# Mamba layers: both dt products at state 9, evacuations and norm moved by a state, softplus behind dBu of state 13

## The chip, the cores and the metric

The kernel runs on one core of one Trainium2 chip. The metric is the time of the whole kernel on the device in microseconds (us). The engines of the core are TensorE (PE in the rows; its weight loads are PEld), VectorE (DVE), ScalarE (ACT), GpSimd (POOL) and SyncE (SP, which only issues transfers here). They run side by side and wait for one another by semaphores.

## What is computed

A chain of four networks over 16 batches. Only the first is touched by the change: a mamba model of 4 layers over 320 tokens (64 of context ahead of 256) with 256 inner channels and 16 states. After it come three networks of attention and feed-forward stages. The part of a mamba layer that matters:

```python
xi = silu(conv(xi))
dt, Bm, Cm = split(xi @ xp_w.T)
dt = softplus(dt @ dtp_w.T + dtp_b)
dA = exp(dt[..., None] * A)                      # decay of 16 states
dBu = dt[..., None] * Bm * xi[..., None]
h = dA * h + dBu                                 # scan over the tokens, per state
y = sum over the states of h * C
y = (y + xi * Dp) * silu(z)                      # gate
x = x + y @ op_w.T
```

## The kernel before

Channels lie on the 128 partitions, in two halves side by side; tokens lie along the free dimension. A step n is one batch of one layer, so there are 64 steps (n from 0 to 63), 16 for each layer. In the last layer the 64 context tokens are left out of all that follows the scan, so products and sums there have 512 elements a partition in place of 640.

In a step, the 16 states go through a pipeline of four engines. For each state i:

- **GpSimd** makes dbu(i) = dtx * B(i) (`make_dbu`, L550) into a ring of four buffers; dbu(i) waits for scan i-4.
- **ScalarE** makes decay(i) = exp(A(i) * dt) into one of two pairs of PSUM banks (`decay`, L382), which product i-2 (or scan i-2) must have left.
- **VectorE** scans (L466), then multiplies by C(i) (`cmul`, L474) into a ring of four SBUF buffers. For states 1, 4, 7 and 10 (`BY_POOL`) the scan writes to SBUF and GpSimd makes the product instead (`multiply`, L558).
- **TensorE** adds the products up with a matmul against the identity (`y_mm`, L242, four matmul records for each state).

Between the states, each engine does work for the next steps. Its place is written by hand: a table in each engine's program (`before(n)` for TensorE, ahead of y_mm(i); `beside(n)` for ScalarE, behind decay(i+1); `amid(n)` for VectorE, between scan i and product i) maps a state to what is done there. The parts that the change and the prediction speak of:

- Norm of step n+2: ScalarE squares (L315), TensorE averages (`ms`, L187), ScalarE makes the reciprocal root with Ln and Exp (`norm`, L319 and L321), VectorE multiplies (`normed`, L444) behind scan 5, and TensorE starts the convolution `xi_mm` (L202) ahead of y_mm(6).
- For step n+2, ahead of y_mm(9), TensorE makes B and C (`bc_mm`, L211) in bank F[0] and the first half of dt (`dt_mm`, L221) in F[1]; the second half of dt goes into F[0], so it waits until `bc_ev` (ScalarE, L341) has taken B and C out. `spread` (ScalarE, L348 and L349: Abs and Relu) takes each half of dt out, `decay_of_dt` (L354) makes u = exp(-|x|), `squares` (L365) squares u with four shifts, and `lead` (L369) scales the first.
- Softplus of step n+1: VectorE's `log1p` behind scan 9 is three instructions (L454) with both inputs in SBUF: the first reads two squares (in the rows `ratio<-sqr`), two more read a square and the running product (`ratio<-sqr,ratio`). GpSimd's `softplus` has three parts, lp = u * ratio (L529, it waits for the last ratio), dt = lp + mx (L533), dtx = dt * xi (L537). The first decay of step n+1 needs dt, the first dbu needs dtx.
- Behind scan 0 of step n, VectorE's `gate` (L482) of step n-1 waits for y_mm(15) of that step; products wait for nothing of it, but stand behind it.
- Once in each of the layers 0, 1 and 2, at its fifth step (n = 4, 20, 36), the next layer's weights are prepared: `conv_weights` on GpSimd behind dbu 7 (L541), `wdt_mm` on TensorE ahead of state 9 (L192), `layer_vectors` and `wdt_ev` on ScalarE at state 9 (L301 to L310); bc_mm of step n+2 waits for wdt_ev.
- SP writes B and C to scratch (L164) and reads them back, broadcast, in four chunks each (L168 and L173), each chunk when its last reader in the step before is done.

GpSimd's order in a step, before: dbu 0 to 3, product 1, dbu 4 to 6, product 4, dbu 7 to 9, product 7, dbu 10, 11, lp, dbu 12, product 10, dt, dbu 13, dtx, dbu 14, 15.

Of the kernel before, what the change touches and what calls it, by code (L numbers as in the profile page):

```python
# [42 lines left out]
NQ = len(LOG1P)  # L43
# [9 lines left out]
def mamba(nc, sb, ps, sem, dram, hT, ident, ones_mean, eps, scratch):  # L53
# [4 lines left out]
    STEPS = LAYERS * NB  # L58
# [78 lines left out]
    with nc.Block() as block:  # L137
# [45 lines left out]
        def _(pe):  # L183
# [22 lines left out]
            def bc_mm(n):  # L206
                pe.wait_ge(s["silu"], n * 2 + 2)
                if n >= 2 and new_layer(n - 2):
                    pe.wait_ge(s["wdt"], (new_layer(n - 2) + 1) * 2)
                for i in range(HALF):  # L210
                    mm = pe.matmul(F[0][:2 * NS, :TOK], xpbc[layer(n) % 2][:, i, :], xi[n % 2][:, i, :],  # L211
                                   start=(i == 0), stop=(i == HALF - 1))
                mm.then_inc(s["bc_mm"], 1)

            def dt_mm(n, h):
                if h == 0:
                    pe.wait_ge(s["silu"], n * 2 + 2)
                else:
                    pe.wait_ge(s["bcf"], n + 1)
                for i in range(HALF):  # L220
                    mm = pe.matmul(F[1 - h][:, :TOK], wdt[layer(n) % 2][:, i, h * P:(h + 1) * P], xi[n % 2][:, i, :],  # L221
                                   start=(i == 0), stop=(i == HALF - 1))
                mm.then_inc(s["dt_mm"], 1)
# [33 lines left out]
            def before(n):  # L257

                more, far = n + 1 < STEPS, n + 2 < STEPS
                return {  # L260
                    0: lambda: (z_mm(n + 1, 0) if more else None, z_mm(n + 1, 1) if more else None, dx_mm(n)),
                    3: lambda: ms(n + 2) if far else None,
                    4: lambda: out_mm(n - 1) if n else None,
                    6: lambda: xi_mm(n + 2, 0) if far else None,
                    7: lambda: xi_mm(n + 2, 1) if far else None,
                    9: lambda: (bc_mm(n + 2), dt_mm(n + 2, 0)) if far else None,
                    11: lambda: dt_mm(n + 2, 1) if far else None,
                }

            wdt_mm(0)  # L270
# [23 lines left out]
        def _(act):  # L294
# [22 lines left out]
            def norm(n):  # L317
                act.wait_ge(s["ms_mm"], n + 1)
                a(lnv[:], F[0][:, :TOK], ACT.Ln, bias=eps[:, 0:1]).then_inc(s["lnv"], 1)  # L319
                act.wait_ge(s["lnv"], n + 1)  # L320
                a(F[0][:, :TOK], lnv[:], ACT.Exp, scale=-0.5).then_inc(s["rstd"], 1)  # L321
# [16 lines left out]
            def bc_ev(n):  # L338
                act.wait_ge(s["bc_mm"], n + 1)
                after(act, s["bcw"], 16 * (n - 1))  # L340
                a(bcf[n % 2][:], F[0][:2 * NS, :TOK], ACT.Copy).then_inc(s["bcf"], 1)  # L341

            def spread(n, h):
                if h == 0:
                    after(act, s["dt"], n - 1)
                act.wait_ge(s["dt_mm"], n * 2 + (h + 1))
                bias = vec[layer(n) % 2][:, V_DTB + h:V_DTB + h + 1]
                a(ab[:, h, :], F[1 - h][:, :TOK], ACT.Abs, bias=bias).then_inc(s["spread"], 1)  # L348
                a(mx[n % 2][:, h, :], F[1 - h][:, :TOK], ACT.Relu, bias=bias).then_inc(s["spread"], 1)  # L349
# [11 lines left out]
            def squares(n, which):  # L361
                act.wait_ge(s["u"], n + 1)
                after(act, s["ratio"], n * (NQ - 1))
                for i in which:
                    a(sqr[i][:], u[n % 2][:], ACT.Square, bias=shifts[:, i:i + 1]).then_inc(s["sqr"], 1)  # L365

            def lead(n):
                act.wait_ge(s["sqr"], n * NQ + NQ)
                a(sqr[0][:], sqr[0][:], ACT.Identity, bias=shifts[:, NQ:NQ + 1], scale=LOG1P_LEAD).then_inc(s["lead"], 1)  # L369

            def decay(n, i):
# [13 lines left out]
            def beside(n):  # L385

                more, far = n + 1 < STEPS, n + 2 < STEPS
                return {
                    0: lambda: square(n + 2) if far else None,
                    1: lambda: copy_z(n + 1, 0) if more else None,  # L390
                    2: lambda: copy_z(n + 1, 1) if more else None,
                    3: lambda: norm(n + 2) if far else None,
                    4: lambda: squares(n + 1, (1,)) if more else None,
                    5: lambda: squares(n + 1, (2,)) if more else None,
                    6: lambda: squares(n + 1, (3,)) if more else None,
                    7: lambda: lead(n + 1) if more else None,
                    8: lambda: silus(n + 2 if far else None, n + 1) if more else None,
                    10: lambda: bc_ev(n + 2) if far else None,
                    11: lambda: spread(n + 2, 0) if far else None,
                    12: lambda: spread(n + 2, 1) if far else None,  # L400
                    13: lambda: decay_of_dt(n + 2) if far else None,
                    14: lambda: squares(n + 2, (0,)) if far else None,
                }

            nc.scalar.preload_act_table_set("natural_log_exp_and_others")
# [18 lines left out]
            for n in range(STEPS):  # L424
                todo = beside(n)
                for i in range(NS):
                    if i + 1 < NS:
                        decay(n, i + 1)
                    elif n + 1 < STEPS:
                        decay(n + 1, 0)  # L430
                    if i in todo:
                        todo[i]()
                    if i == 9 and new_layer(n):
                        layer_vectors(new_layer(n))
                        wdt_ev(new_layer(n))

        @block.vector
        def _(dve):
# [85 lines left out]
        @block.gpsimd  # L524
        def _(gp):
            def softplus(n, part):
                if part == 0:
                    gp.wait_ge(s["ratio"], (n + 1) * (NQ - 1))
                    gp.tensor_tensor(lp[:], u[n % 2][:], ratio[:], ALU.mult).then_inc(s["lp"], 1)  # L529
                elif part == 1:  # L530
                    after(gp, s["dA"], (n - 1) * NS)
                    gp.wait_ge(s["lp"], n + 1)
                    gp.tensor_tensor(dt[n % 2][:], lp[:], mx[n % 2][:], ALU.add).then_inc(s["dt"], 1)  # L533
                else:
                    after(gp, s["dbu"], (n - 1) * NS)
                    gp.wait_ge(s["dt"], n + 1)
                    gp.tensor_tensor(dtx[n % 2][:], dt[n % 2][:], xi[n % 2][:], ALU.mult).then_inc(s["dtx"], 1)  # L537

            def conv_weights(l):
                gp.wait_ge(s["wts"], (l + 1) * 16 * W_DMAS)  # L540
                gp.tensor_tensor(wconv[l % 2][:], cwb[:], bcast(wi[l % 2][:, 0:HALF * P], 1, TAPS),  # L541
                                 ALU.mult).then_inc(s["wconv"], 1)

            def make_dbu(n, i):
                if i == 0:
                    gp.wait_ge(s["dtx"], n + 1)
                if i % CHUNK == 0:
                    gp.wait_ge(bl[i // CHUNK], 16 * (n + 1))
                after(gp, s["scan"], n * NS + i - RING + 1)
                gp.tensor_tensor(DBUH[i % RING][:, :, :TOK], dtx[n % 2][:], bcast(Bb[i // CHUNK][:, i % CHUNK, :], 1, HALF),  # L550
                                 ALU.mult).then_inc(s["dbu"], 1)

            def multiply(n, i):
                gp.wait_ge(cl[i // CHUNK], 16 * (n + 1))
                gp.wait_ge(s["scan"], n * NS + (i + 1))
                t = used(n)
                h = STH[i % RING][:, :, t:TOK]
                gp.tensor_tensor(h, h, bcast(Cb[i // CHUNK][:, i % CHUNK, t:], 1, HALF), ALU.mult).then_inc(s["pmul"], 1)  # L558

            for i in range(RING):  # L560
                gp.memset(dbu[i][:, TOK:UNIT], 0.0).then_inc(s["zeros"], 1)
            gp.wait_ge(s["zeros"], 3 + RING)
            conv_weights(0)
            for part in range(3):
                softplus(0, part)
            for n in range(STEPS):
                for i in range(NS):
                    make_dbu(n, i)
                    if i - 2 in BY_POOL:
                        multiply(n, i - 2)  # L570
                    if 11 <= i < 14 and n + 1 < STEPS:
                        softplus(n + 1, i - 11)
                    if i == 7 and new_layer(n):
                        conv_weights(new_layer(n))

# [1141 lines left out]
```

## Time and profile before

| | |
|---|---|
| median of 3 runs | 4833.95 us (4833.05 to 4834.81) |
| the profiled execution's own time | 4835.54 us |
| its span, first to last instruction | 4833.8 us |
| mean granted TensorE clock, share of full | 0.951 |
| busy: PE, DVE, ACT, POOL | 4234.3, 3557.1, 3080.5, 2954.8 us |
| the 64 mamba steps | about 68 us to 2650 us of the span |

A row of a timeline has the start, the length (from the first start to the last end where several instructions are merged, with xN), the engine, the line, the operation and its tiles; in brackets at the end is the idle time of the engine before it and what ended it. Such idle time counts for the whole kernel only where nothing else is later still.

### The profile page before, as it was taken

Reading aid. Unit: us, or ns where it says so; the run is one execution under the profiler, and the core shown is the slowest. Engines: PE = TensorE matmul, PEld = TensorE weight load, DVE = VectorE, ACT = ScalarE, POOL = GpSimd, SP = SyncE. Lnnn points to the kernel's source line nnn. Section 1 sums busy time; section 2 is a strip of 40 time slices with the busy share of each in tenths; the row PEclk is TensorE's granted clock in tenths of the full one; section 3 lists DMA queues with packets and bytes.
Section 4 is the critical chain, followed back from the end, with each engine's and each line's share of the span. In section 5 each row is a group of like instructions: output and inputs, shape, how many; then the busy total and the mean of one; then the engine's idle time right before and its main releaser. Section 6 shows DMA issues by size and latency. Waiting matters only on the chain. (4 is left out here: it accounts for less than half of the span.)

```text
span 4833.8 us, 60981 instructions
## 1 busy us (share of the span) xinstructions
PE 4234.3 (88%) x18792; PEld 2778.4 (57%) x18792; DVE 3557.1 (74%) x4593; ACT 3080.5 (64%) x6924; POOL 2954.8 (61%) x2190
## 2 busy tenths in 40 slices
PE   6888888888888888877776999999999999999998
PEld 3455445554455555555554666777766467777664
DVE  4999999999999999999998565555556355555563
ACT  5666666666666666677775556666655366666553
POOL 4888888888888888888887233444423044444230
PEclk8999999999999999999998999999999999999999
DMA  4333333333343333333332000000000000000000
GB/s 145 134 131 127 130 127 137 129 132 132 127 139 131 132 127 127 131 143 136 133 138 92 18 0 16 1 1 1 1 7 0 18 16 1 1 1 1 7 0 18
DMA packets 88520, 361.81 MB, mean 75 GB/s; under 512 B 11424, under 2 KB 18496, under 8 KB 88224
## 3 DMA queue, kind: packets, MB, share of 16 engines
q1 hardware_dynamic: 88224, 358.23, 20.8%
q8 instruction: 141, 2.31, 0.2%
q14 instruction: 155, 1.27, 0.1%
HBM read 353.47 MB, written 4.72 MB: 74 GB/s over the span
## 5 line engine op out<-in xcount | busy, mean ns | idle before, releaser
L242 PE MATMUL banks<-st,ident 128*128 128x320 f32 (+1 forms) x4096 | 1333.9, 462 | 485.1 <-POOL st L558 268.1
L550 POOL TENSOR_TENSOR dbu<-dtx,Bb 128x640 f32<-128x640 f32 x1024 | 1555.0, 1548 | 0.2
L242 PEld LDWEIGHTS banks<-st,ident 128*128 128x128 f32 x4096 | 785.7, 202 | 976.2 <-DVE st L474 379.6
L382 ACT ACTIVATE banks<-dt,aneg 128x320 f32<-128x320 f32 x2048 | 1000.4, 521 | 524.2 <-DVE st L474 512.1
L466 DVE TENSOR_TENSOR_SCAN banks<-banks,dbu 128x641 f32<-128x641 f32 x768 | 1143.4, 1489 | 146.0 <-POOL dbu L550 86.2
L1260 POOL TENSOR_TENSOR pb_s<-pb_s,rc_s 128x512 f32<-128x512 f32 x512 | 521.3, 1039 | 703.1 <-DVE rc_s L1222 703.1
L474 DVE TENSOR_TENSOR st<-banks,Cb 128x640 f32<-128x640 f32 (+1 forms) x768 | 606.4, 790 | 57.8 <-DVE banks L466 0.5
L1217 DVE TENSOR_REDUCE nmx_s<-banks 128x2 f32<-128x512 f32 x512 | 317.8, 682 | 348.7 <-PE banks L1049 348.7
L1174 ACT ACTIVATE pb_s<-banks,nmx_s 128x256 f32<-128x256 f32 x1024 | 469.4, 484 | 112.7 <-DVE nmx_s L1217 112.7
L558 POOL TENSOR_TENSOR st<-st,Cb 128x640 f32<-128x640 f32 (+1 forms) x256 | 376.3, 1470 | 226.4 <-DVE st L466 225.0
L1228 DVE COPY pT_s<-banks 128x512 f32<-128x512 f32 x512 | 341.3, 676 | 183.7 <-PE banks L1063 183.5
L938 POOL TENSOR_TENSOR pb_x<-pb_x,rc_x 128x1024 f32<-128x1024 f32 x96 | 182.5, 1901 | 373.6 <-DVE rc_x L885 373.6
L466 DVE TENSOR_TENSOR_SCAN st<-banks,dbu 128x641 f32<-128x641 f32 x256 | 379.7, 1483 | 0.0
L202 PE MATMUL banks<-hn,wconv 128*128 128x320 f32 x1024 | 301.8, 438 | 3.5 <-DVE hn L444 3.5
L1025 PE MATMUL banks<-hn_s,weights 128*128 128x256 f32 x1024 | 258.7, 396 | 4.4 <-ACT hn_s L1151 4.4
L1049 PE MATMUL banks<-QK_s 64*128 64x256 f32 x2048 | 257.1, 391 | 0.0
L1063 PE MATMUL banks<-ident,pb_s 128*128 128x128 f32 x2048 | 247.1, 273 | 3.1 <-ACT pb_s L1174 2.3
L1077 PE MATMUL banks<-pT_s,V_s 128*64 128x256 f32 x2048 | 249.3, 385 | 0.0
L202 PEld LDWEIGHTS banks<-hn,wconv 128*128 128x128 f32 x1024 | 196.8, 192 | 86.2 <-DVE hn L444 5.3
L1063 PEld LDWEIGHTS banks<-ident,pb_s 128*128 128x128 f32 x2048 | 231.2, 141 | 19.4 <-issue 4.3
L1049 PEld LDWEIGHTS banks<-QK_s 64*128 64x128 f32 x2048 | 188.2, 187 | 68.3 <-issue 48.6
L1025 PEld LDWEIGHTS banks<-hn_s,weights 128*128 128x128 f32 x1024 | 186.1, 192 | 67.9 <-issue 47.2
(147 smaller groups left out, 6367.3 us busy)
## 6 DMA issues: line engine op xcount, KB each, us to landing
Bb<-scratch SPq DMA_DIRECT2D x256, 640.0 KB, 3.8
Cb<-scratch SPq DMA_DIRECT2D x256, 640.0 KB, 3.8
scratch<-bcf SPq DMA_DIRECT2D x64, 40.0 KB, 3.4
hT<-in_xT SPq DMA_DIRECT2D x1, 2048.0 KB, 9.0
cwb<-in_cw SPq DMA_DIRECT2D x8, 256.0 KB
out_xT<-hT SPq DMA_DIRECT2D x8, 256.0 KB, 2.1
wi<-in_wi SPq DMA_DIRECT2D x4, 256.0 KB
weights<-in_L_qT SPq DMA_DIRECT2D x1, 512.0 KB, 4.0
```

The source lines that it names most:

```text
L202: mm = pe.matmul(F[h][:, :TOK], wconv[layer(n) % 2][:, k, h * P:(h + 1) * P], hn[:, k:k + TOK], start=(k == 0), stop=(k == TAPS - 1))
L242: mm = pe.matmul(PY[:, h, used(n):TOK], ident[:], STH[i % RING][:, h, used(n):TOK], start=False, stop=(i == NS - 1))
L382: e = a(DAH[i % 2][:, h, :TOK], dt[n % 2][:, h, :], ACT.Exp, scale=aneg[layer(n) % 2][:, h, i:i + 1])
L466: v.tensor_tensor_scan(h, x, dbu[i % RING][:, :UNIT + TOK], 0.0, ALU.mult, ALU.add).then_inc(s["scan"], 1)
L474: v.tensor_tensor(STH[i % RING][:, :, t:TOK], DAH[i % 2][:, :, t:TOK], bcast(Cb[i // CHUNK][:, i % CHUNK, t:], 1, HALF), ALU.mult).then_in ...
L550: gp.tensor_tensor(DBUH[i % RING][:, :, :TOK], dtx[n % 2][:], bcast(Bb[i // CHUNK][:, i % CHUNK, :], 1, HALF), ALU.mult).then_inc(s["dbu"], 1)
L558: gp.tensor_tensor(h, h, bcast(Cb[i // CHUNK][:, i % CHUNK, t:], 1, HALF), ALU.mult).then_inc(s["pmul"], 1)
L1025: mm = pe.matmul(W[i][:, k * SEQ:(k + 1) * SEQ], w[x][:, p * P:(p + 1) * P], hn[n % 2][:], start=True, stop=True)
L1049: mm = pe.matmul(S[2 * i + e][:, t * SEQ:(t + 1) * SEQ], qk[at, 0, t * P:(t + 1) * P], qk[at, 1, :], start=True, stop=True)
L1063: mm = pe.transpose(S[h][:, k * SEQ + t * P:k * SEQ + (t + 1) * P], pb[g % 2][h][:, t, k * P:(k + 1) * P], ident[:])
L1174: a(pb[g % 2][h][:, t, :], S[h][:, t * SEQ:(t + 1) * SEQ], ACT.Exp, bias=nmx[g % 2][h][:, t:t + 1], accum_out=sm[g % 2][h][:, t:t + 1]).th ...
L1260: gp.tensor_tensor(x, x, bcast(rc[g % 2][h][:], 2, SEQ), ALU.mult).then_inc(s["pn"], 1)
```

## The change

Four engines' orders are edited; no instruction is added or removed.

- TensorE: the second half of dt moves from ahead of y_mm(11) to ahead of y_mm(9), behind the first half.
- ScalarE: norm moves from state 3 to state 4 and squares 1 from state 4 to state 3; bc_ev, both spreads, decay_of_dt and square 0 each move a state forward (from 10 to 14 to 9 to 13); in the steps that prepare a layer, layer_vectors and wdt_ev now come ahead of what the table has at state 9. `lead` waits only for the square that it reads.
- GpSimd: the order from dbu 11 on becomes dbu 12, 13, lp, product 10, dt, dbu 14, dtx, dbu 15.

```diff
--- before.py
+++ after.py
@@ -263,8 +263,7 @@
                     4: lambda: out_mm(n - 1) if n else None,
                     6: lambda: xi_mm(n + 2, 0) if far else None,
                     7: lambda: xi_mm(n + 2, 1) if far else None,
-                    9: lambda: (bc_mm(n + 2), dt_mm(n + 2, 0)) if far else None,
-                    11: lambda: dt_mm(n + 2, 1) if far else None,
+                    9: lambda: (bc_mm(n + 2), dt_mm(n + 2, 0), dt_mm(n + 2, 1)) if far else None,
                 }
 
             wdt_mm(0)
@@ -365,7 +364,7 @@
                     a(sqr[i][:], u[n % 2][:], ACT.Square, bias=shifts[:, i:i + 1]).then_inc(s["sqr"], 1)
 
             def lead(n):
-                act.wait_ge(s["sqr"], n * NQ + NQ)
+                act.wait_ge(s["sqr"], n * NQ + 1)
                 a(sqr[0][:], sqr[0][:], ACT.Identity, bias=shifts[:, NQ:NQ + 1], scale=LOG1P_LEAD).then_inc(s["lead"], 1)
 
             def decay(n, i):
@@ -389,17 +388,17 @@
                     0: lambda: square(n + 2) if far else None,
                     1: lambda: copy_z(n + 1, 0) if more else None,
                     2: lambda: copy_z(n + 1, 1) if more else None,
-                    3: lambda: norm(n + 2) if far else None,
-                    4: lambda: squares(n + 1, (1,)) if more else None,
+                    3: lambda: squares(n + 1, (1,)) if more else None,
+                    4: lambda: norm(n + 2) if far else None,
                     5: lambda: squares(n + 1, (2,)) if more else None,
                     6: lambda: squares(n + 1, (3,)) if more else None,
                     7: lambda: lead(n + 1) if more else None,
                     8: lambda: silus(n + 2 if far else None, n + 1) if more else None,
-                    10: lambda: bc_ev(n + 2) if far else None,
-                    11: lambda: spread(n + 2, 0) if far else None,
-                    12: lambda: spread(n + 2, 1) if far else None,
-                    13: lambda: decay_of_dt(n + 2) if far else None,
-                    14: lambda: squares(n + 2, (0,)) if far else None,
+                    9: lambda: bc_ev(n + 2) if far else None,
+                    10: lambda: spread(n + 2, 0) if far else None,
+                    11: lambda: spread(n + 2, 1) if far else None,
+                    12: lambda: decay_of_dt(n + 2) if far else None,
+                    13: lambda: squares(n + 2, (0,)) if far else None,
                 }
 
             nc.scalar.preload_act_table_set("natural_log_exp_and_others")
@@ -428,11 +427,11 @@
                         decay(n, i + 1)
                     elif n + 1 < STEPS:
                         decay(n + 1, 0)
-                    if i in todo:
-                        todo[i]()
                     if i == 9 and new_layer(n):
                         layer_vectors(new_layer(n))
                         wdt_ev(new_layer(n))
+                    if i in todo:
+                        todo[i]()
 
         @block.vector
         def _(dve):
@@ -563,13 +562,24 @@
             conv_weights(0)
             for part in range(3):
                 softplus(0, part)
+            def beside(n):
+
+                more = n + 1 < STEPS
+                return {
+                    3: lambda: multiply(n, 1),
+                    6: lambda: multiply(n, 4),
+                    9: lambda: multiply(n, 7),
+                    13: lambda: (softplus(n + 1, 0) if more else None, multiply(n, 10),
+                                 softplus(n + 1, 1) if more else None),
+                    14: lambda: softplus(n + 1, 2) if more else None,
+                }
+
             for n in range(STEPS):
+                todo = beside(n)
                 for i in range(NS):
                     make_dbu(n, i)
-                    if i - 2 in BY_POOL:
-                        multiply(n, i - 2)
-                    if 11 <= i < 14 and n + 1 < STEPS:
-                        softplus(n + 1, i - 11)
+                    if i in todo:
+                        todo[i]()
                     if i == 7 and new_layer(n):
                         conv_weights(new_layer(n))
```

## Rows read from the trace of the kernel before

**Rows 1.** Windows view: stretch, each engine's busy time, TensorE clock; layers 0-2, layer 3.
```profile
68.00:2034.30 1966.30, 1620.46 (x5084) 982.89 (x5084) 1783.71 (x1630) 1346.45 (x2563) 1668.56 (x1106) 0.93 0.37 130
2034.30:2650.00 615.70, 469.90 (x1640) 324.43 (x1640) 559.69 (x541) 425.80 (x813) 529.01 (x363) 0.91 0.36 130
```

**Rows 2.** Waits view, 100 to 2700 us: total us, times, longest.
```profile
ACT ab L348 <- PE banks L221: 190.5, 65, 3.9
...
DVE banks L466 <- POOL dbu L550: 83.0, 105, 1.0
...
DVE banks L466 <- ACT banks L382: 44.8, 82, 1.1
DVE yz L482 <- PE banks L242: 42.6, 43, 1.9
```

**Rows 3.** Timeline of VectorE, steps 22 and 23: start, length, instruction, idle time before.
```profile
1003.85 1.50 DVE L466 TENSOR_TENSOR_SCAN banks<-banks,dbu 128x641 f32<-128x641 f32 x1 [0.88 <-POOL dbu L550]
...
1006.85 1.50 DVE L466 TENSOR_TENSOR_SCAN banks<-banks,dbu 128x641 f32<-128x641 f32 x1 [0.58 <-POOL dbu L550]
...
1008.46 0.83 DVE L474 TENSOR_TENSOR st<-banks,Cb 128x640 f32<-128x640 f32 x1
1009.20 1.49 DVE L466 TENSOR_TENSOR_SCAN banks<-banks,dbu 128x641 f32<-128x641 f32 x1
...
1022.67 1.50 DVE L466 TENSOR_TENSOR_SCAN banks<-banks,dbu 128x641 f32<-128x641 f32 x1 [0.61 <-ACT banks L382]
```

**Rows 4.** Timeline of ScalarE, the same step.
```profile
1020.74 0.53 ACT L319 ACTIVATE lnv<-banks,eps 128x320 f32<-128x320 f32 x1 [1.39 <-PE banks L187]
...
1021.68 0.96 ACT L382 ACTIVATE banks<-dt,aneg 128x320 f32<-128x320 f32 x2
...
1037.10 0.98 ACT L382 ACTIVATE banks<-dt,aneg 128x320 f32<-128x320 f32 x2 [1.44 <-DVE st L474]
```

**Rows 5.** Timeline of SP's queue, the same step.
```profile
1012.61 0.32 SPq L164 DMA_DIRECT2D scratch<-bcf  x1
```

**Rows 6.** Timeline of GpSimd, the same step.
```profile
1029.40 1.54 POOL L558 TENSOR_TENSOR st<-st,Cb 128x640 f32<-128x640 f32 x1 [1.14 <-DVE st L466]
1030.89 3.04 POOL L550 TENSOR_TENSOR dbu<-dtx,Bb 128x640 f32<-128x640 f32 x2
1036.41 1.55 POOL L529 TENSOR_TENSOR lp<-u,ratio 128x640 f32<-128x640 f32 x1 [2.48 <-DVE ratio L454]
```

**Rows 7.** Timeline of VectorE, the same step, log1p.
```profile
1032.91 1.70 DVE L454 SCALAR_TENSOR_TENSOR ratio<-sqr 128x640 f32<-128x640 f32 x1
1034.65 1.69 DVE L454 SCALAR_TENSOR_TENSOR ratio<-sqr,ratio 128x640 f32<-128x640 f32 x2
```

**Rows 8.** Timeline of both engines in step 4, log1p.
```profile
253.31 3.63 POOL L550 TENSOR_TENSOR dbu<-dtx,Bb 128x640 f32<-128x640 f32 x2
...
254.24 1.31 DVE L454 SCALAR_TENSOR_TENSOR ratio<-sqr 128x640 f32<-128x640 f32 x1
...
255.59 2.90 DVE L454 SCALAR_TENSOR_TENSOR ratio<-sqr,ratio 128x640 f32<-128x640 f32 x2
```

**Rows 9.** The line of log1p: count, ns min/median/max.
```profile
L454 DVE SCALAR_TENSOR_TENSOR ratio<-sqr,ratio x128: 824/825/2043, 50.1 to 2597.1; 128x640 f32<-128x640 f32 x128
```

**Rows 10.** Timeline of TensorE and VectorE at three gates (steps 22, 23, 51).
```profile
1011.67 1.34 PE L242 MATMUL banks<-st,ident 128*128 128x320 f32 x4 [0.99 <-DVE st L474]
...
1013.05 0.82 DVE L482 TENSOR_TENSOR yz<-banks,sz 128x640 f32<-128x640 f32 x1
...
1049.52 1.34 PE L242 MATMUL banks<-st,ident 128*128 128x320 f32 x4 [1.18 <-DVE st L474]
...
1051.85 2.50 PE L242 MATMUL banks<-st,ident 128*128 128x320 f32 x4 [0.99 <-DVE st L474]
...
1054.39 0.82 DVE L482 TENSOR_TENSOR yz<-banks,sz 128x640 f32<-128x640 f32 x1 [1.19 <-PE banks L242]
...
2190.82 0.69 DVE L482 TENSOR_TENSOR yz<-banks,sz 128x512 f32<-128x512 f32 x1 [0.76 <-PE banks L242]
```

## The prediction

> **What bounds the kernel now.** I read first the windows view by stage [rows 1]: the four mamba layers take 1966.3 us for the first three and 615.7 us for the fourth. VectorE is busy 1783.7 and 559.7 us of them, ScalarE and GpSimd less, so VectorE sets the pace; what follows, to 4833.8 us, holds nothing that the change touches and stays as it is. Then the waits of VectorE [rows 2]: it waits 83.0 us for GpSimd's dbu, 44.8 us for ScalarE's decay and 42.6 us for TensorE's sum ahead of the gate. Then one step, the end of step 22 and the middle of 23, in order of time [rows 3]. In a step VectorE stands three times ahead of a scan: 0.61 us at state 5 (for ScalarE), 0.88 us at state 13 (for GpSimd), 0.58 us at state 14 (for GpSimd here, in other steps for ScalarE's decay). Without a wait an instruction starts 0.09 us before the one ahead ends (scan at 1009.20, product until 1009.29), so a removed wait is worth 0.09 more than it shows: 0.70 + 0.97 + 0.67 = 2.33 us a step.
>
> **Part 1, norm a state later (ScalarE).** The wait at state 5 comes from Ln, which stands ahead of decay 5 and waits 1.39 us for the mean square [rows 4]. The change puts squares 1, which waits for nothing late, there, and Ln and Exp (1020.74 to 1021.68, 0.94 us) behind decay 5. Decay 5 can start when product 3 ends, at about 1020.7 (scan 4, which begins as product 3 ends, runs 1.49 until 1022.67 - 0.61 = 1022.06), is done about 1021.7, and scan 5 may begin at 1021.98. The moved pair then ends about 1022.7; its reader, the normalisation behind scan 5, starts at 1023.4, and decay 6, now behind it, ends 1023.7, against 1024.6 for scan 6. So the wait goes and nothing takes its place; the nearest reader has 0.7 us to spare.
>
> **Part 2, both dt products at state 9 (TensorE), evacuations a state sooner (ScalarE).** The second dt product needs the bank that B and C leave, so TensorE now stands for bc_ev with y_mm(9), and what follows it, queued behind. Bc_ev follows decay 10 at once, 1.4 us ahead of decay 11 [rows 4]; the product is done about 1 us after y_mm(9) could have started. Product 13 of VectorE, some 8 us later, is the first to need y_mm(9): free. ScalarE's 190.5 us of waiting for that product ahead of Abs [rows 2] go, and decays 13 and 14 come early. The two Abs/Relu pairs, Exp and square 0 each lie a state sooner in gaps where ScalarE waits for VectorE. SP only finds bcf ready some 3 us sooner; its write to scratch leaves at 1012.61 [rows 5], long behind either, held by the loads of the step before, and no load follows from it sooner. In the three steps that prepare a layer, wdt's evacuation now stands ahead of bc_ev; decay 11 waits for VectorE meanwhile. The relaxed wait of lead frees nothing: the squares are ahead of it on the same engine. Cost of this part 0.
>
> **Part 3, dbu 12 and 13 ahead of softplus (GpSimd).** Before, GpSimd runs dbu 10 and 11 and stands 2.48 us for the last ratio, then needs softplus, dbu 12, product 10 and softplus again before dbu 13 [rows 6]. Now dbu 12 and 13 come where it stood. From the last ratio's end R, softplus 0 runs R + 0.1 to 1.6; product 10 must wait for scan 10, which starts at R + 0.65, so it runs R + 2.3 to 3.8; softplus 1 to 5.3; dbu 14 to 6.85, softplus 2 to 8.4, dbu 15 to 9.9. Scan 14 is 8.4 us behind scan 10 without waits (four scans, three products, at the spacings of the step), at R + 9.05, scan 15 at R + 11.4: dbu 14 and 15 are ready 2.2 and 1.5 us early. So both waits go. Bought with what? The work in the hole is no longer alone.
>
> **The price: ratio.** log1p is three instructions with both inputs in SBUF. In the ordinary step the first one starts 1.02 us before dbu 11 ends and takes 1.70 us; the two behind it run while GpSimd waits, 1.69 us together, 0.83 each [rows 6, 7]. In step 4, GpSimd is later by the conv weights and has dbu 10 and 11 back to back under the first two ratios [rows 8]: the first takes 1.31 us, ending 0.68 us after dbu 10; dbu 11 is stretched to 2.13 us; the second ratio takes 2.90 - 0.83 - 0.03 = 2.04 us and ends 0.68 us after dbu 11. The longest of the 128 is 2.04, the median 0.83 [rows 9]; the three layer steps, 4, 20 and 36, each have one of that length. The changed order makes this picture in every step: dbu 11, 12, 13 without a pause. Ratio 1 ends as now; dbu 12 (2.13) ends about 1.4 us after it; ratio 2 takes 2.04; dbu 13 is stretched likewise, ratio 3 takes 2.04. That is 2 x 1.22 = 2.43 us more on VectorE a step. Where GpSimd meets ratio 1 doesn't move: product 7 waits for scan 7 both before and after [rows 6].
>
> A rule of the Trainium skill, "SBUF — State Buffer", section "Who interferes with whom", reads this so: a VectorE instruction with two SBUF inputs and a GpSimd one that reads SBUF exclude each other, and the later one is fully blocked until the first ends. The trace agrees in kind (1.70 and 2.04 against 0.83); taken to the letter, with a whole dbu of 1.54 ahead of each ratio, it would give 2.37 us a ratio and 0.33 x 123 = 41 us more than my sum.
>
> **Sum.** Gain: [rows 2] have 83.0 + 44.8 = 127.8 us of waits at scans, 187 of them, so 127.8 + 187 x 0.09 = 145. Cost: 126 ratios of the second kind lie inside the steps, 3 are paid already, 123 x 1.22 = 150. In the three layer steps the first ratio meets dbu 10 0.7 us sooner: 3 x 0.6 = 2. Together +7 us: the stalls are exchanged for slower ratios.
>
> **The gate.** It waits for y_mm(15). In one kind of step TensorE's clock is at its upper level (2.4 GHz), the four matmuls take 1.34 us and no wait is left; in the other it is at 1.2 GHz, they take 2.50 us and the gate waits 1.19 us [rows 10]. TensorE had stood 0.99 us ahead of y_mm(15) in both, and longer, 1.18 us, ahead of y_mm(14) in the second. After the change both gaps are 0.99, with product 14 no longer late. No row shows this spacing. Bounds: no step waits (-43 us), or every one does, 48 x 1.19 + 16 x 0.76 (the fourth layer, narrower) = 69, +26. I take the present share, a little lower because one gap shrinks: -3. Sum +4.
>
> The profiled execution took 4835.5 us, 1.7 more than its span of 4833.8; the median of the runs is 4833.95, 1.6 below it. The difference of 4 us goes on the median: **4838 us**.
>
> **Rivals.**
> - *No exclusion for the later ratios* (VectorE gets through both times): only the stalls go, 4834 - 145 - 3 = 4686. For it: [rows 7], where two ratios run at 0.83, but with GpSimd idle. Against it: all three cases with GpSimd busy. 0.07.
> - *One of the two is spared*, as dbu 13 might come too late to be ahead of ratio 3: 4838 - 75 = 4763. Against: dbu 11 followed its predecessor at once in [rows 8]. 0.07.
> - *The clock stays up at the gate*: 4834 + 7 - 43 = 4798. 0.10.
> - *Slower: the clock is low at y_mm(15) in every step*, as TensorE now works in short pieces with equal gaps from state 12 on. 4834 + 7 + 26 = 4867. It decides early: the time leaves "same" where the gate's waits pass 46 us, 0.71 us a step, as against 0.66 now (42.6 over 64). 0.10.
> - *Slower: each ratio waits for the whole dbu*, 2.37 us: 4838 + 41 = 4879. Against: 2.04 three times. 0.04.
> - *The change doesn't do what it says*: a scan 13 still waits, because ring buffers or scan 9 hold dbu 13. Scan 9 ends 1033.0, dbu 13 would start after 1035; I give it nothing of its own.
> - My forecast, stalls and ratios cancelling: 0.62.
>
> **How the numbers follow.** About 0.2% (10 us) is what a measurement of this kernel tells from no change: 4824 to 4844 is "same". The forecast's 0.62 divides into 0.52 same, 0.08 slower and 0.02 faster, since the sum is a difference of 150 and 145 and the gate can take either sign. Faster: 0.02 + 0.07 + 0.07 + 0.10 = 0.26. Slower: 0.08 + 0.10 + 0.04 = 0.22. The range 4798 to 4868 holds the forecast and the two clock cases, 0.82.
>
> **What would show it.** Right: the scans' waits near zero at states 5, 13, 14; ratio<-sqr,ratio at a mean near 2.04 (0.85 now), dbu's mean up by some 0.07 us; GpSimd's wait for ratio down from 2.48 to about 0.8 us (dbu 13 ends 0.68 ahead of the last ratio); steps again near 41 us in the first three layers; ScalarE's wait ahead of Abs gone. Wrong: ratios at 0.83 (then some 4690), a new wait of a scan for dbu 14 or 15, or a gate that waits never or always.

## The result, and the profile after

The changed kernel takes 4825.72 us (median of 20 runs, 4820.7 to 4832.98), the kernel before 4833.65 us (20 runs, 4830.13 to 4836.71): a ratio of 0.9984, 95% interval [0.9978, 0.9991]. That is 8 us or 0.16% faster, where 4 us slower had been forecast. The step that failed is one term of the sum, the gate's; the rest of the sum held. The diff edits the orders of three engines, TensorE, ScalarE and GpSimd; VectorE's is untouched, so log1p stays behind scan 9 and it is GpSimd's work that comes to lie beside it.

The waits view of the changed kernel over the same stretch as [rows 2] (total us, times, longest):

```profile
POOL lp L528 <- DVE ratio L453: 44.8, 59, 0.8
...
DVE yz L481 <- PE banks L242: 29.3, 35, 1.2
...
DVE banks L465 <- POOL dbu L549: 1.9, 3, 0.6
```

The scans' waits, 83.0 + 44.8 us before, are 1.9 us. ScalarE's 190.5 us ahead of Abs [rows 2] are 1.1 us, in two waits. GpSimd still waits for the last ratio, 44.8 us in 59 waits, 0.76 each. The price stands in the groups of VectorE's instructions:

```profile
L465 DVE TENSOR_TENSOR_SCAN banks<-banks,dbu 128x641 f32<-128x641 f32 x756 | 1121.9, 1484 | 1.9 <-POOL dbu L549 1.9
...
L453 DVE SCALAR_TENSOR_TENSOR ratio<-sqr,ratio 128x640 f32<-128x640 f32 x124 | 253.4, 2043 | 4.3
...
L453 DVE SCALAR_TENSOR_TENSOR ratio<-sqr 128x640 f32<-128x640 f32 x62 | 102.0, 1644 | 0.0
```

The second kind of ratio has a mean of 2043 ns where it was 854 (median 825 [rows 9]): 124 of them are busy 253.4 us. The first kind is as before (1646 ns). One log1p in order of time, both engines, to be read beside [rows 6] and [rows 7]:

```profile
413.60 1.71 DVE L453 SCALAR_TENSOR_TENSOR ratio<-sqr 128x640 f32<-128x640 f32 x1
415.34 4.12 DVE L453 SCALAR_TENSOR_TENSOR ratio<-sqr,ratio 128x640 f32<-128x640 f32 x2
```

```profile
411.57 7.21 POOL L549 TENSOR_TENSOR dbu<-dtx,Bb 128x640 f32<-128x640 f32 x4
419.55 1.54 POOL L528 TENSOR_TENSOR lp<-u,ratio 128x640 f32<-128x640 f32 x1 [0.76 <-DVE ratio L453]
```

GpSimd runs dbu 10 to 13 without a pause, 7.21 us for four in place of 6.0; VectorE needs 4.12 us for ratios 2 and 3 in place of 1.69. What these rows leave open is the gate. Two gates, to be read beside [rows 10]; the first in the profile above:

```profile
680.21 0.82 DVE L481 TENSOR_TENSOR yz<-banks,sz 128x640 f32<-128x640 f32 x1 [0.70 <-PE banks L242]
```

```profile
1213.43 0.82 DVE L481 TENSOR_TENSOR yz<-banks,sz 128x640 f32<-128x640 f32 x1 [0.72 <-PE banks L242]
```

The second is of a second profile of the same kernel (e0). Beside steps without a wait and with 1.19 us there are now long series with 0.54 to 0.73 us, mostly 0.70 to 0.73, little over half the old wait. TensorE ahead of that second gate, the sums of states 14 and 15:

```profile
1209.02 2.19 PE L242 MATMUL banks<-st,ident 128*128 128x320 f32 x4 [0.99 <-DVE st L473]
1211.36 2.03 PE L242 MATMUL banks<-st,ident 128*128 128x320 f32 x4 [0.15 <-DVE st L473]
```

In [rows 10], at the end of step 23, the low clock took all of y_mm(15) (2.50 us) and nothing of y_mm(14) (1.34). Here it takes most of y_mm(14) and is over before y_mm(15) ends: both lengths are between 1.34 and 2.50. The low stretch lies earlier in the step, and less of it falls on the sum that the gate waits for.

A table for this kernel and the experiments. The stretch goes from the first gate's start to the last one's (both stand in the profile's answer on the gate's line), the rest is the stretch less the gate's waits in it; 63 steps lie in it, so 6.3 us in the rest is 0.1 us a step. The gate's waits are those of the waits view, with two corrections: in e3, e5 and e7 the first gate's own wait (0.64, 1.19 and 0.90 us) lies ahead of the stretch and is left out, and in e2 the last one (1.22 us, at 2739 us) lies behind the view's window of 100 to 2700 us and is counted. Only one profiled execution stands behind each row.

| kernel | stretch, us | gate's waits | rest | ratio 2, 3, mean ns | time, us (its kernel before) |
|---|---|---|---|---|---|
| before | 2535.7 | 42.6 | 2493.1 | 854 | 4833.65 |
| changed, first profile | 2526.3 | 29.3 | 2497.0 | 2043 | 4825.72 (4833.65) |
| changed, second (e0) | 2528.7 | 31.7 | 2497.0 | 2043 | 4831.57 (4839.62) |
| e2, GpSimd's order alone | 2628.8 | 26.0 | 2602.8 | 2041 | 4929.80 (4838.61) |
| e3, TensorE and ScalarE alone | 2512.6 | 55.9 | 2456.7 | 854 | 4810.48 (4838.61) |
| e4, the hole kept | 2365.7 | 4.3 | 2361.4 | 855 | 4660.88 (4838.61) |
| e5, ratios from PSUM | 2367.7 | 15.6 | 2352.1 | 821 | 4667.29 (4838.61) |
| e6, changed and filled | 2502.0 | 1.2 | 2500.8 | 2043 | 4801.65 (4839.62) |
| e7, hole and filled | 2414.2 | 47.8 | 2366.4 | 854 | 4711.69 (4839.62) |
| e8, norm put back | 2540.6 | 5.1 | 2535.5 | 2044 | 4841.83 (4839.62) |
| e9, one ratio covered | 2430.3 | 4.2 | 2426.1 | 1464 | 4729.87 (4835.14) |
| e10, before and filled | 2500.1 | 1.2 | 2498.9 | 854 | 4797.47 (4835.14) |

The gate's line in the kernel before and in the changed one, with the first and last start:

```profile
L482 DVE TENSOR_TENSOR yz<-banks,sz x64: 674/824/825, 111.6 to 2647.3; 128x640 f32<-128x640 f32 x48, 128x512 f32<-128x512 f32 x16
```

```profile
L481 DVE TENSOR_TENSOR yz<-banks,sz x64: 671/824/826, 110.1 to 2636.4; 128x640 f32<-128x640 f32 x48, 128x512 f32<-128x512 f32 x16
```

### The profile page after: what moved, and what is told of

It reads as the page before. It is cut to its first block and busy times, and to the rows that moved or that the text cites. A ratio compares the mean times of both kernels' runs of the same rounds, so it can differ in the third digit from the quotient of the medians.

```text
span 4820.1 us, 60981 instructions
## 1 busy us (share of the span) xinstructions
PE 4206.1 (87%) x18792; PEld 2751.7 (57%) x18792; DVE 3688.2 (77%) x4593; ACT 3087.7 (64%) x6924; POOL 3030.2 (63%) x2190
## 5 line engine op out<-in xcount | busy, mean ns | idle before, releaser
L242 PE MATMUL banks<-st,ident 128*128 128x320 f32 (+1 forms) x4096 | 1352.0, 470 | 501.8 <-DVE st L473 265.4
L549 POOL TENSOR_TENSOR dbu<-dtx,Bb 128x640 f32<-128x640 f32 x1024 | 1625.7, 1619 | 0.1
L242 PEld LDWEIGHTS banks<-st,ident 128*128 128x128 f32 x4096 | 805.2, 208 | 1017.8 <-DVE st L473 445.4
L465 DVE TENSOR_TENSOR_SCAN banks<-banks,dbu 128x641 f32<-128x641 f32 x768 | 1139.7, 1484 | 16.8 <-ACT banks L381 14.9
L453 DVE SCALAR_TENSOR_TENSOR ratio<-sqr,ratio 128x640 f32<-128x640 f32 x128 | 259.1, 2024 | 4.4
```

Of the source, the lines that this page charges most:

```text
L242: mm = pe.matmul(PY[:, h, used(n):TOK], ident[:], STH[i % RING][:, h, used(n):TOK], start=False, stop=(i == NS - 1))
L465: v.tensor_tensor_scan(h, x, dbu[i % RING][:, :UNIT + TOK], 0.0, ALU.mult, ALU.add).then_inc(s["scan"], 1)
```

## The experiments

**e5: is it the second SBUF input?** The changed kernel, with the two later ratios reading a PSUM bank in place of the running product. It leaves out softplus's log term, so its output is another.

```diff
+                    if psum and i > 1:
+                        v.scalar_tensor_tensor(ratio[:], sqr[i][:], 0.0, DAH[1][:, :, :TOK], ALU.mult,
+                                               ALU.mult).then_inc(s["ratio"], 1)
+                        continue
...
-                    9: lambda: log1p(n + 1) if more else None,
+                    9: lambda: log1p(n + 1, True) if more else None,
```

> The changed kernel, but the second and third ratio of each log1p inside the steps read one input from PSUM in place of SBUF and multiply by 0 (so softplus lacks its log term: the output is another). GpSimd's order is the changed one, busy beside them. Theory A (it is the second SBUF input that shuts GpSimd and VectorE out of each other): both take about 0.83 us with GpSimd busy, dbu 13 is back at 1.54, a step is 37.9 us without its gate, 4645 to 4715 us in all. Theory C (any VectorE instruction of this kind is slower beside a busy GpSimd): they stay near 2.04 and the time at 4826.

Measured: 0.9647 [0.963, 0.966], 4667.29 us. The two kinds of ratio in the groups of VectorE:

```profile
L457 DVE SCALAR_TENSOR_TENSOR ratio<-sqr 128x640 f32<-128x640 f32 x62 | 102.2, 1648 | 0.0
L454 DVE SCALAR_TENSOR_TENSOR ratio<-sqr,banks 128x640 f32<-128x640 f32 x124 | 101.7, 821 | 4.3
```

With GpSimd's order untouched, 821 ns each in place of 2043, while the first ratio, still with both inputs in SBUF, keeps its 1648. So theory C falls: GpSimd being busy does not slow these two by itself. It is the pair of SBUF inputs on VectorE against a GpSimd instruction that reads SBUF. The Trainium skill, "SBUF — State Buffer", section "Who interferes with whom", has just this distinction (one SBUF input does not contend, two do), and the runs agree with it. The rest of a stretch falls by 145 us against the changed kernel; the ratios alone are 253.4 - 101.7 = 152 us of busy time, and scans wait 4.9 us for ScalarE that they did not wait before.

**e4: keep the hole, and move only what delayed dbu 13 and 14.** The changed kernel, TensorE's and ScalarE's new orders included, with another order on GpSimd; from dbu 11 on: lp, dbu 12, dbu 13, product 10, dbu 14, dt, dbu 15, dtx.

```diff
-                    13: lambda: (softplus(n + 1, 0) if more else None, multiply(n, 10),
-                                 softplus(n + 1, 1) if more else None),
-                    14: lambda: softplus(n + 1, 2) if more else None,
+                    11: lambda: softplus(n + 1, 0) if more else None,
+                    13: lambda: multiply(n, 10),
+                    14: lambda: softplus(n + 1, 1) if more else None,
+                    15: lambda: softplus(n + 1, 2) if more else None,
```

> The changed kernel with another order on GpSimd: it stands idle for the ratios as before, then lp, dbu 12, dbu 13, product 10, dbu 14, dt, dbu 15, dtx. Theory A: ratios 2 and 3 take 0.83 again, no scan waits (the closest is dbu 0 of the next step, 0.15 us ahead), a step is 37.9 us without its gate: 4834 - 148 and the gate's share anywhere from none to every step, 4645 to 4715, 4690 the likeliest. Theory B (GpSimd has no room for a hole of 2.5 us in a step of 38 us, as it is busy 35): scans wait for dbu 14, 15 or 0, and the time is 4730 or more.

Measured: 0.9635 [0.962, 0.965], 4660.88 us, 178 us below its kernel before; the likeliest value had been 4690. First GpSimd in order of time, then VectorE's waits:

```profile
1001.35 3.05 POOL L549 TENSOR_TENSOR dbu<-dtx,Bb 128x640 f32<-128x640 f32 x2
1006.88 1.55 POOL L528 TENSOR_TENSOR lp<-u,ratio 128x640 f32<-128x640 f32 x1 [2.48 <-DVE ratio L453]
1008.38 3.05 POOL L549 TENSOR_TENSOR dbu<-dtx,Bb 128x640 f32<-128x640 f32 x2
1011.38 1.55 POOL L557 TENSOR_TENSOR st<-st,Cb 128x640 f32<-128x640 f32 x1
1012.88 1.56 POOL L549 TENSOR_TENSOR dbu<-dtx,Bb 128x640 f32<-128x640 f32 x1
1014.37 1.55 POOL L532 TENSOR_TENSOR dt<-lp,mx 128x640 f32<-128x640 f32 x1
```

```profile
DVE banks L465 <- POOL dbu L549: 9.9, 18, 0.6
...
DVE yz L481 <- PE banks L242: 4.3, 6, 1.2
```

The hole of 2.48 us [rows 6] is back, and the scans wait 9.9 us in all. GpSimd does have room for it: the stall at scans 13 and 14 came from the order behind the hole (lp, dbu 12, product 10 and dt, all ahead of dbu 13), not from the hole.

**e9: half the dose.** As e4, with dbu 12 ahead of lp.

```diff
-                    11: lambda: softplus(n + 1, 0) if more else None,
+                    12: lambda: softplus(n + 1, 0) if more else None,
```

> The order with the hole, but dbu 12 ahead of lp, so that GpSimd is busy beside ratio 2 and idle beside ratio 3: half the dose. Theory A: ratio 2 takes 2.04, ratio 3 0.83, their mean is 1.43, a step without its gate is 37.95 + 1.22 = 39.15 us; with the gate's waits anywhere between none and 0.9 us a step, 4735 to 4795 us. Rival (the time is set by how GpSimd's work is packed, not by the ratios): within 15 us of 4661 or of 4826.

Measured: 0.9786 [0.977, 0.980], 4729.87 us. The rest of the stretch is 64.7 us above e4's and 70.9 below the changed kernel's; the mean of the two ratios is 1464 ns. The time is 5 us below the range that was given, whose lower end had no wait of the gate: the step without its gate is 39.05 us in place of 39.15. One dbu laid beside a ratio costs about 1.0 to 1.1 us a step, two cost the double. A packing of GpSimd's work as the cause would not go so by halves.

**e2 and e3: the parts alone.** e2 is the kernel before with GpSimd's new table, e3 the changed kernel with GpSimd's old order.

```diff
-                    if i - 2 in BY_POOL:
-                        multiply(n, i - 2)
-                    if 11 <= i < 14 and n + 1 < STEPS:
-                        softplus(n + 1, i - 11)
+                    if i in todo:
+                        todo[i]()
```

(e2 has this edit and its table, e3 has its reverse.)

> The kernel before with GpSimd's new order alone (dbu 12 and 13 ahead of softplus). Theory A (the two later ratios of log1p are blocked by dbu 12 and 13 and pay 1.22 us each): waits of scans 13 and 14 go, the 0.6 us at scan 5 stays, ratio<-sqr,ratio has a mean of 2.04, a step without its gate is 40.2 - 1.64 + 2.43 = 41.0 us, so 4845 to 4885 us, slower than before. Theory B (the stalls were worth less than they show, the ratios are a side effect that costs nothing on the path): within 10 us of 4834.

> The changed kernel with GpSimd's old order: the edits of TensorE and ScalarE alone. Theory A: the wait at scan 5 goes (0.69 us a step), the waits for dbu 13 and 14 stay, ratios are 0.83, a step without its gate is 39.5 us: 4795 us if the gate waits as before, up to 4825 if it waits in every step. Theory B (the second dt product behind bc_ev or the moved norm costs what the stalls give): above 4830, with a new wait of a scan or of the gate.

Measured: e2 1.0190 [1.0176, 1.0203], e3 0.9945 [0.993, 0.996]. The waits of VectorE in e2 and e3:

```profile
ACT ab L348 <- PE banks L221: 172.3, 62, 3.1
DVE banks L466 <- ACT banks L382: 94.0, 119, 1.3
...
DVE yz L482 <- PE banks L242: 24.8, 26, 1.2
...
DVE banks L466 <- POOL dbu L550: 0.8, 1, 0.8
```

```profile
DVE banks L465 <- POOL dbu L549: 78.1, 111, 0.9
DVE yz L481 <- PE banks L242: 56.5, 56, 1.2
...
DVE banks L465 <- ACT banks L381: 17.9, 19, 1.1
```

e3 is as expected: in the main only the wait of scan 5 goes (36 us of the rest), and the gate waits longer. It is 28 us below its kernel before, where the whole change is 8 us below: beside the other two parts, GpSimd's new order made the kernel slower by some 20 us. e2 is slower than the range that was given, 4845 to 4885. GpSimd's waits of the scans did go (0.8 us), but ScalarE's rose from 44.8 to 94.0 us. One step shows why: ScalarE around its two spreads, then VectorE's scans 10 and 14, then the same two scans in the kernel before.

```profile
1033.67 0.98 ACT L382 ACTIVATE banks<-dt,aneg 128x320 f32<-128x320 f32 x2
...
1039.67 0.53 ACT L348 ACTIVATE ab<-banks,vec 128x320 f32<-128x320 f32 x1 [2.70 <-PE banks L221]
...
1040.50 0.98 ACT L382 ACTIVATE banks<-dt,aneg 128x320 f32<-128x320 f32 x2
```

```profile
1032.16 1.48 DVE L466 TENSOR_TENSOR_SCAN st<-banks,dbu 128x641 f32<-128x641 f32 x1
...
1041.51 1.50 DVE L466 TENSOR_TENSOR_SCAN banks<-banks,dbu 128x641 f32<-128x641 f32 x1 [0.86 <-ACT banks L382]
```

```profile
1036.98 1.48 DVE L466 TENSOR_TENSOR_SCAN st<-banks,dbu 128x641 f32<-128x641 f32 x1
...
1047.03 1.50 DVE L466 TENSOR_TENSOR_SCAN banks<-banks,dbu 128x641 f32<-128x641 f32 x1 [0.57 <-ACT banks L382]
```

Abs of the second half waits 2.70 us for the second dt product, which in e2 still stands behind y_mm(10), and so behind product 10; decay 14 follows it, and scan 14 waits 0.86 us. GpSimd's new order doesn't make product 10 later: it starts 1.62 us behind the start of scan 10 (1033.78), in the kernel before 2.43 (1039.41). The late decay was there before too, but scan 13 had already waited 0.89 us for dbu 13 (1044.04), so that scan 14 was due later and only 0.57 us of it showed. With the dbu waits gone, scan 14 is due sooner and meets the decay in full. So part 2 of the change costs nothing, as forecast, but it can't be left out either: e8 below, which has everything of the change except norm, is at 4841.83 us, e2 at 4929.80, with kernels before that agree to 1 us. The earlier dt product and evacuations are worth 88 us, once GpSimd's order has changed (67 us of the rest and 21 us of the gate's waits). This the prediction had not priced, as it costed the parts together.

**e8: norm put back.**

```diff
-                    3: lambda: squares(n + 1, (1,)) if more else None,
-                    4: lambda: norm(n + 2) if far else None,
+                    3: lambda: norm(n + 2) if far else None,
+                    4: lambda: squares(n + 1, (1,)) if more else None,
```

> The changed kernel with norm back at state 3 and squares 1 at state 4. The sum says 0.69 us a step for this edit: the wait of scan 5 for ScalarE is back at 0.6 us, a step without its gate is 40.26 + 0.69 = 40.95 us, and the time is up by 43 us less what the gate's waits give back, at most 30: 4839 to 4869. Rival (the scan's wait was covered by another one): within 5 us of the changed kernel.

Measured: 1.0007 [0.9998, 1.0016], 4841.83 us, 10.3 us above the changed kernel of the same call.

```profile
DVE banks L465 <- ACT banks L381: 32.5, 65, 0.6
...
DVE yz L481 <- PE banks L242: 5.1, 7, 1.2
```

The scan's wait is back, 32.5 us, and the rest is 38.5 us longer, 0.61 a step against 0.69 in the sum. But the time rises by 10 only, because the gate's waits fall from 31.7 to 5.1 us. What an edit takes from a step, the gate can add, and the reverse.

**e0, e6 and e10: the gate.** e0 is the changed kernel unedited. e6 (from the changed kernel) and e10 (from the kernel before) have one more matmul behind the sums of states 12, 13 and 14, of a tile of zeros that is set once at the start.

```diff
                 mm.then_inc(s["y_mm"], 1)
+                if 11 < i < 15:
+                    pe.matmul(PY[:, 0, used(n):TOK], ident[:], none[:, used(n):], start=False, stop=False)
```

> The changed kernel once more, for a second profile beside the others of this call. The gate's waits were 29.3 us in its first profile against 42.6 in the kernel before, and its runs spread over 12 us. Theory G (what is left between sum and result is the clock at y_mm(15), which falls differently from run to run): a step without its gate is 40.26 us again to 0.02, the gate's waits are between 20 and 43 us in all, and the time follows them, 4820 to 4835. Rival: the step without the gate differs by over 0.1 us.

> The changed kernel with one more matmul of 320 columns behind y_mm of states 12, 13 and 14 (the identity times a tile of zeros, into the same sum), so that TensorE's gaps ahead of y_mm(14) and (15) are half as long. Theory G: the clock stays at its upper level there, the gate's waits fall below 8 us in all, and the time is 20 to 30 us below the changed kernel's, 4795 to 4805 where that has 4826. Rival (the wait belongs to y_mm(15) itself or to its start after a gap): the waits stay at 25 us or more, the time within 6 us.

> The kernel before with the filling matmuls behind y_mm of states 12, 13 and 14 and nothing else. Theory G: the gate's waits fall from 42.6 to below 10 us and the time by 30 to 43 us, to 4791 to 4808 where the kernel before has 4834 to 4839. Rival (the backlog behind the late product 10, to which the filling adds, reaches y_mm(15)): gate's waits as before or longer, 4830 or more.

Measured: e0 0.9983 [0.9974, 0.9992]; e6 0.9919 [0.991, 0.993], 29.9 us below e0; e10 0.9924 [0.991, 0.994], 37.7 us below its kernel before. e0 has the same rest to 0.1 us and the gate's waits at 31.7 us. TensorE in e6, states 13 to 15:

```profile
1234.42 1.34 PE L243 MATMUL banks<-st,ident 128*128 128x320 f32 x4 [0.45 <-DVE st L477]
1235.61 0.70 PE L247 MATMUL banks<-none,ident 128*128 128x320 f32 x2
1236.76 1.34 PE L243 MATMUL banks<-st,ident 128*128 128x320 f32 x4 [0.45 <-DVE st L477]
1237.94 0.70 PE L247 MATMUL banks<-none,ident 128*128 128x320 f32 x2
1239.09 1.34 PE L243 MATMUL banks<-st,ident 128*128 128x320 f32 x4 [0.45 <-DVE st L477]
```

The gaps ahead of the sums shrink from 0.99 to 0.45 us, the y_mm shown take 1.34 us each, and the gate's waits fall to 1.2 us in all (one wait, at the last step) in both kernels. So the gate's waits are the low clock at y_mm(15), before and after the change, and shorter gaps with more matmuls in them remove it. More matmuls made the kernel faster.

The gaps at the end of a step don't decide alone. TensorE in e8 (norm put back), states 10 to 13 and state 15:

```profile
1208.50 7.22 PE L242 MATMUL banks<-st,ident 128*128 128x320 f32 x16 [1.75 <-POOL st L557]
...
1218.50 1.34 PE L242 MATMUL banks<-st,ident 128*128 128x320 f32 x4 [0.99 <-DVE st L473]
```

The gap ahead of y_mm(15) is the same 0.99 us, yet the sum runs at the upper level, and only 7 gates of 64 wait. The low stretch is there all the same, but earlier: the granted clock is 0.50 from 1208 to 1213 us and 1.00 from 1214 us on, over 4 us ahead of y_mm(15), and sixteen matmuls take 7.22 us, where twelve at the upper level take 3.39. VectorE waits for none of those sums. The mean granted clock is 0.960 in e8 and 0.959 in e0, with 5.1 and 31.7 us of the gate's waits. So what the gate waits is set by where in the step the low stretch falls, not only by how much of it there is.

**e7: the hole and the filling.**

> The order with the hole for the ratios (4661 us) and the same filling matmuls. Its gate waits only 4.4 us in all, so theory G expects the time unchanged to 5 us, 4656 to 4663. Rival (filling also helps elsewhere, or costs TensorE time that it lacks): more than 5 us either way.

Measured: 0.9739 [0.973, 0.975], 4711.69 us, slower than e4 by 51 us. The edits are those of e4 and e6. TensorE and VectorE at the end of a step:

```profile
644.70 5.07 PE L243 MATMUL banks<-st,ident 128*128 128x320 f32 x12 [3.42 <-POOL st L562]
649.60 0.70 PE L247 MATMUL banks<-none,ident 128*128 128x320 f32 x2
650.14 1.24 PE L243 MATMUL banks<-st,ident 128*128 128x320 f32 x4
...
652.83 0.70 PE L247 MATMUL banks<-none,ident 128*128 128x320 f32 x2
653.37 1.24 PE L243 MATMUL banks<-st,ident 128*128 128x320 f32 x4
```

```profile
654.65 0.82 DVE L485 TENSOR_TENSOR yz<-banks,sz 128x640 f32<-128x640 f32 x1 [0.78 <-PE banks L243]
```

Here the rival held. Product 10 comes later in this order, behind dbu 12 and 13; TensorE stands 3.42 us for it, starts its backlog at the low clock (5.07 us for three states, of which the first matmuls are the slow ones), and has no gap left, as in e4, where the gate hardly waits; each filling matmul then pushes y_mm(15) back, and the gate waits 48.7 us. In these runs filling paid where there were gaps, and cost where there were none.

## Why the prediction was right or wrong

- **Parts 1 and 3, the stalls: right.** 127.8 us of scan waits went to 1.9; nothing took their place. The scans were also a little shorter without waits (756 had a mean of 1489 ns and 1125.5 us in all before, 1484 ns and 1121.9 us after), 3.6 us that the sum did not have. The 0.09 us of overlap for each wait can only be had by difference: 147.5 for the ratios less 125.9 of waits and 3.6 of scans is +18.0, and the rest rose by 3.9 only, which leaves 14.1 us for 184 waits, 0.08 each.
- **The price of the ratios: right.** 2043 ns forecast as 2.04, 147.5 us more for 124 (253.4 less 105.9) where the sum had 150 for 123. e5, e9 and e4 tie it to the second SBUF input, dose by dose. The Trainium skill's rule to the letter, as the prediction read it (a whole dbu ahead of each ratio, 2.37 us), would have been wrong by 41 us; the three rows of step 4 were the better price. The 2 us for the layer steps did not show (ratio 1 kept its mean; in step 4 it takes 1.29 us, 1.31 before).
- **GpSimd's and ScalarE's room: right,** with the order of e2 as the case in which it fails: there the dt product and evacuations are late and scan 14 waits.
- **The rest of the sum:** +7 forecast, +3.9 measured (2497.0 less 2493.1).
- **The gate: the step that failed.** "I take the present share, a little lower because one gap shrinks: -3." It was -13.3 us in one profile and -10.9 in the other. The bounds had it (-43 to +26), the point was too near the old share. The step knew two kinds of gate, none and 1.19 us, and asked how many there would be of each. The runs showed a third kind, 0.54 to 0.73 us, because the low stretch begins at y_mm(14): in e0 42 gates wait, as many as the 43 before, but 0.75 us each in place of 0.99; in the first profile 35 wait, 0.84 each. With -12 in place of -3 the sum is 7 - 12 = -5, and with the rest as measured -8, the result. As stalls and ratios cancel to a few us, the sign of the whole hung on this small term.
- **The range and the rivals:** the faster clock case stood at 4798 with a full removal; what came was a quarter to a third of it. The slower one, with every gate waiting, did not come. The prediction did say that the gate can take either sign, and gave a faster result 0.26 in all. That the measured time lies near the forecast comes from the cancelling of the two large terms, which was worked out; the size of the small one was a guess between its bounds.

Open: why the low stretch falls where it does. In the changed kernel it lies on y_mm(14) and (15) in the long series (y_mm(15) done early, 0.7 us of waiting), on the sums of states 10 to 12 in steps without a wait (e0, 588.66 us: twelve matmuls in 4.92 us, y_mm(13) to (15) 1.34 each), and there and again on y_mm(15) in steps with 1.19 us (first profile, 1034.74 us: twelve in 5.06, y_mm(15) 2.50). That filling removes the waits is shown; a rule that would have given -12 in advance is not. The mean step of the first three layers is near 41 us, as forecast, in the kernel before (40.96), the changed one (40.80 and 40.89) and e8 (41.05), but by different steps: without a wait of the gate most take 40.19, 40.26 and 40.99 us. The single executions differ by up to 8 us in what lies behind the last gate (2183.6 us in e3, 2191.4 in e0), though the change touches nothing there, so the last us of the balance are not resolved.

## What to carry to other kernels

An idle hole of an engine can be what another engine lives on: before moving work into it, look whether the neighbour's instructions in the same stretch run at their short or long duration, and find a stretch where they already overlap. Here some 144 us of stalls were real and 147.5 us came back as longer instructions whose waits no view lists; keeping the hole and reordering behind it gave 3.6%. When two large terms cancel, say that the small clock term has the sign, and try whether it can be filled: three more matmuls a step gave 0.6 and 0.8% in two kernels with gaps, and cost 1.1% in one with a backlog.

## What the runs showed of the hardware

TensorE's clock was at its lower level (2.50 in place of 1.34 us for y_mm) although the gaps ahead were only about 1 us; with 0.45 us gaps no gate but the last waited, in two kernels. With the same 0.99 us gap y_mm(15) could also run at the upper level (e8), when the low stretch fell on earlier sums. And the exclusion of VectorE and GpSimd has a cost that depends on where the two meet: 1.70 us for the first ratio, which starts 1.02 us before a dbu ends, 2.04 for each one that follows back to back beside a dbu, 0.82 to 0.83 alone or from PSUM.
